# Key chunks of 128 in the memory attention, a two-tile lookahead in the grouped inputs, and projection weights loaded in four parts

### Which function is being tuned?

```python
# layers 0 and 2, on normalised h: memory attention, D = 256, 1500 memory tokens
scores = einsum('bsd,bmd->bsm', h, ctx) / sqrt(D)
scores = where(mask[:, None, :], scores, -1e30)
x = x + einsum('bsm,bmd->bsd', softmax(scores), ctx)
...
# layer 6: 16 query heads and 4 key/value heads of 128
q, k, v = h @ wq, h @ wk, h @ wv
q, k = rms_norm(q, q_norm_w), rms_norm(k, k_norm_w)
q, k = q * cos + rotate_half(q) * sin, k * cos + rotate_half(k) * sin
...                                    # attention over 1500 memory keys and the own 56 keys
x = x + out @ wo
```

### What was edited?

Three stages are edited. Memory attention: keys go in 11 chunks of 128 and one of 92, partition p of chunk c holds key 128c + p, and `cN` is loaded in pieces of one key (1 KB), 11 to a partition, with a second small transfer for the last 92 keys; the probabilities are no longer permuted by the exponential. Grouped inputs: the normalisation goes from one VectorE instruction to 20 ScalarE instructions of one head each; the rotation goes in two groups of heads (0 to 7, 8 to 19), each with its own signal; TensorE and ScalarE run two tiles ahead; VectorE computes the variance of the next tile before it rotates the present one. Grouped projection: its weights come in four transfers of 512 KB, each with its own semaphore.

```diff
 stage_memory_attention
+ROW = 128
+REST = M - (NCH - 1) * ROW
...
-                src = dram["ctx"][b].rearrange("(n p c) d -> p n (c d)", n=NB, p=CH)
-                dst = cN[:, b % 4, :, :].rearrange("p (n c) d -> p n (c d)", n=NB)
-                for p in (slice(0, LONG), slice(LONG, CH)):
-                    sp.dma_start(dst[p], src[p]).then_inc(core.cN_loaded[b % 4].sem, 16)
+                src = dram["ctx"][b]
+                sp.dma_start(cN[:, b % 4, 0:NCH - 1, :], src[0:M - REST].rearrange("(c p) d -> p c d", p=ROW))\
+                  .then_inc(core.cN_loaded[b % 4].sem, 16)
+                sp.dma_start(cN[0:REST, b % 4, NCH - 1, :], src[M - REST:M]).then_inc(core.cN_loaded[b % 4].sem, 16)
...
-                    dve.tensor_copy(probsT[:, 4 * r:4 * r + 4, :],
-                                    ps[0:CH, t % 2, r, :].rearrange("p (c q) -> p c q", q=128))\
-                       .then_inc(sig["ma_probs_dve"].sem, 1)
+                    full = min(4, NCH - 1 - 4 * r)
+                    ins = dve.tensor_copy(probsT[:, 4 * r:4 * r + full, :],
+                                          ps[:, t % 2, r, 0:128 * full].rearrange("p (c q) -> p c q", q=128))
+                    if r == 2:
+                        ins = dve.tensor_copy(probsT[0:REST, NCH - 1, :], ps[0:REST, t % 2, r, 128 * full:128 * full + 128])
+                    ins.then_inc(sig["ma_probs_dve"].sem, 1)
...
-                act.activation(probs[:, t % 2, :].rearrange("q (n c p) -> q n c p", n=NB, p=CH),
-                               ps[:, t % 2, :, 0:W].rearrange("q n (p c) -> q n c p", p=CH),
+                act.activation(probs[:, t % 2, :].rearrange("q (n w) -> q n w", n=NB), ps[:, t % 2, :, 0:W],
...
 stage_grouped_inputs
-        kinds = ((0, 0, HG), (1, HG, HA))
+        halves = ((0, HG // 2), (HG // 2, HA))
...
             make(0)
+            make(1)
             for t in range(NT):
-                if t + 1 < NT:
-                    make(t + 1)
-                pe.wait_ge(sig["gi_rotated"].sem, sig["gi_rotated"].at(t + 1))
+                if t + 2 < NT:
+                    make(t + 2)
                 for c in range(HA // 4):
                     n = t * (HA // 4) + c
+                    pe.wait_ge(sig["gi_rotated"].sem, sig["gi_rotated"].at(2 * t + 1 + (4 * c >= HG // 2)))
...
-            square(0)
-            for t in range(NT):
-                if t + 1 < NT:
-                    square(t + 1)
...
+            def normalise(t):
+                act.wait_ge(sig["rstd_ready"].sem, sig["rstd_ready"].at(t + 1))
+                if t >= 2:
+                    act.wait_ge(sig["gi_rotated"].sem, sig["gi_rotated"].at(2 * (t - 1)))
+                for lo, hi in halves:
+                    for h in range(lo, hi):
+                        ins = act.activation(n_[:, t % 2, h, :, :].rearrange("p a d -> p (a d)"), raw[:, t % 2, h, :],
+                                             ACT.Copy, scale=rstd[:, t % 2, h:h + 1])
+                    ins.then_inc(sig["normed"].sem, 1)
...
+            square(0)
+            square(1)
+            for t in range(NT):
+                normalise(t)
+                if t >= 1:
+                    evacuate(t - 1)      # the copies of L1516 to L1524, as before
+                if t + 2 < NT:
+                    square(t + 2)
+            evacuate(NT - 1)
...
-                dve.tensor_tensor(n_[:, :, :, :].rearrange("p h a d -> p h (a d)"), raw[:, t % 2, :, :],
-                                  spread(rstd[:, :], 2, HDG), ALU.mult).then_inc(sig["normed"].sem, 1)
...
+            def rotate(t, half):
+                lo, hi = halves[half]
+                dve.wait_ge(sig["normed"].sem, sig["normed"].at(2 * t + half + 1))
+                if t >= 2:
+                    dve.wait_ge(sig["turned"].sem, sig["turned"].at((HA // 4) * (t - 1)))
+                r, n = rot[:, t % 2, :, :, :], n_[:, t % 2, :, :, :]
+                for i, first, end in ((0, lo, min(hi, HG)), (1, HG, hi)):
+                    if first >= end:
+                        continue
...                          # the same products, differences and sums, on heads first to end
+            variance(0)
             for t in range(NT):
...
+                if t + 1 < NT:
+                    variance(t + 1)
+                rotate(t, 0)
+                rotate(t, 1)
 stage_grouped_project
-            sp.dma_start(wo[:, :, :], dram["L3_wo"]).then_inc(sig["lin_w"].sem, 16)
+            for j in range(4):
+                sp.dma_start(wo[:, j * part:(j + 1) * part, :], dram["L3_wo"][:, j * part:(j + 1) * part, :])\
+                  .then_inc(loaded[j].sem, 16)
...
-            pe.wait_ge(sig["lin_w"].sem, sig["lin_w"].at(16))
...
+                    if t == 0 and h % part == 0:
+                        pe.wait_ge(loaded[h // part].sem, loaded[h // part].at(16))
```

More of the change, by code:

```diff
@@ L193, in stage_memory_attention @@
     with ExitStack() as st:
-        cN = st.enter_context(nc.sbuf_tensor(tag + "cN", [CH, 4, NCH, D], F32))
+        cN = st.enter_context(nc.sbuf_tensor(tag + "cN", [ROW, 4, NCH, D], F32))
         probs = st.enter_context(nc.sbuf_tensor(tag + "probs", [128, 2, M], F32))
-        probsT = st.enter_context(nc.sbuf_tensor(tag + "probsT", [CH, NCH, 128], F32))
+        probsT = st.enter_context(nc.sbuf_tensor(tag + "probsT", [ROW, NCH, 128], F32))
         mask_u8 = st.enter_context(nc.sbuf_tensor(tag + "mu8", [B, M], U8))
@@ L211, in stage_memory_attention @@
         W = M // NB
+        rows = lambda c: min(ROW, M - c * ROW)
         @block.sync
@@ L267, in _ @@
                     act.wait_ge(sig["ma_read"].sem, sig["ma_read"].at(t))
-                act.activation(probsT[:, 4:8, :], ps[0:CH, t % 2, 1, :].rearrange("p (c q) -> p c q", q=128),
+                act.activation(probsT[:, 4:8, :], ps[:, t % 2, 1, :].rearrange("p (c q) -> p c q", q=128),
                                ACT.Copy).then_inc(sig["ma_probs_act"].sem, 1)
@@ L301, in _ @@
                     for c in range(4 * r, 4 * r + 4):
-                        last = pe.transpose(ps[0:CH, t % 2, r, (c % 4) * 128:(c % 4 + 1) * 128],
-                                            probs[:, t % 2, c * CH:(c + 1) * CH], core.ident[:, :])
+                        n = rows(c)
+                        last = pe.transpose(ps[0:n, t % 2, r, (c % 4) * 128:(c % 4 + 1) * 128],
+                                            probs[:, t % 2, c * ROW:c * ROW + n], core.ident[:, :])
                     last.then_inc(sig["ma_turned"].sem, 1)
@@ L319, in _ @@
                         last = pe.matmul(po[SLOT * j:SLOT * (j + 1), t % 2, 0:D],
-                                         probsT[:, c, SLOT * j:SLOT * (j + 1)], cN[:, b % 4, c, :],
+                                         probsT[0:rows(c), c, SLOT * j:SLOT * (j + 1)], cN[0:rows(c), b % 4, c, :],
                                          start=(c == 0), stop=(c == NCH - 1))
@@ L1438, in stage_grouped_inputs @@
         var = sb("var", [128, HA], F32)
-        rstd = sb("rstd", [128, HA], F32)
-        n_ = sb("n", [128, HA, 2, HALF], F32)
+        rstd = sb("rstd", [128, 2, HA], F32)
+        n_ = sb("n", [128, 2, HA, 2, HALF], F32)
         rot = sb("rot", [128, 2, HA, 2, HALF], F32)
@@ L1502, in square @@
                 if t >= 2:
-                    act.wait_ge(sig["normed"].sem, sig["normed"].at(t - 1))
+                    act.wait_ge(sig["normed"].sem, sig["normed"].at(2 * (t - 1)))
                 act.activation(raw[:, t % 2, :, :], ps[:, :, :], ACT.Copy).then_inc(sig["copied"].sem, 1)
@@ L1510, in square, with evacuate @@
                 act.activation(v[:, t, :], pv[:, :], ACT.Copy).then_inc(sig["gi_v_out"].sem, 1)
-            square(0)
-            for t in range(NT):
-                if t + 1 < NT:
-                    square(t + 1)
+            def normalise(t):
[7 more added lines that the diff above has]
+                    ins.then_inc(sig["normed"].sem, 1)
+            def evacuate(t):
                 for c in range(HA // 4):
@@ L1529, in _ @@
                 pool.wait_ge(sig["var_ready"].sem, sig["var_ready"].at(t + 1))
-                pool.tensor_tensor(rstd[:, :], var[:, :], core.halfneg[:, 0:HA], ALU.pow)\
+                pool.tensor_tensor(rstd[:, t % 2, :], var[:, :], core.halfneg[:, 0:HA], ALU.pow)\
                     .then_inc(sig["rstd_ready"].sem, 1)
@@ new lines, in variance @@
+            def variance(t):
+                dve.wait_ge(sig["squared"].sem, sig["squared"].at(t + 1))
+                if t >= 1:
+                    dve.wait_ge(sig["rstd_ready"].sem, sig["rstd_ready"].at(t))
+                link(dve.tensor_reduce(var[:, :], sq[:, :, :], AX.X, ALU.add))
+                dve.tensor_scalar(var[:, :], var[:, :], 1.0 / HDG, RMS_EPS, ALU.mult, ALU.add)\
+                   .then_inc(sig["var_ready"].sem, 1)
+            def rotate(t, half):
[7 more added lines that the diff above has]
+                        continue
+                    for a in range(2):
```

(24 more changed lines are left out.)

### What did one profiled run look like?

One profiled execution on the slowest core, in us unless ns is written; L12 is line 12 of the kernel. 1 busy time (PEld: TensorE's weight loads), 2 busy tenths in 40 slices (PEclk: granted clock), 3 DMA queues, 4 the chain that ended last, 5 costly groups with the idle time before them and its releaser, 6 DMA issues. The chain is left out here.

```text
span 2753.7 us, 40763 instructions
## 1 busy us (share of the span) xinstructions
PE 2443.1 (89%) x14965; PEld 1555.0 (56%) x14965; DVE 1931.6 (70%) x3290; ACT 1367.7 (50%) x1948; POOL 1057.8 (38%) x673
## 2 busy tenths in 40 slices
PE   5588979959999999999999976669999999999878
PEld 2346758725444444444444323358778778778657
DVE  2336679968888888888888813766766766776546
ACT  0114435503777777777777760434444444444313
POOL 0000047612767676776767660230331232133000
PEclk9798989955999999999999986879999999999989
DMA  9373227695352436344451002010000000000012
GB/s 287 84 180 91 78 78 213 207 162 67 56 64 41 63 46 79 52 53 63 57 63 22 31 28 73 14 52 14 12 24 17 7 24 20 10 18 13 31 44 72
DMA packets 183144, 179.71 MB, mean 65 GB/s; under 512 B 110905, under 2 KB 163240, under 8 KB 179647
## 3 DMA queue, kind: packets, MB, share of 16 engines
q1 hardware_dynamic: 182986, 177.61, 30.9%
HBM read 134.58 MB, written 42.42 MB: 64 GB/s over the span
## 5 line engine op out<-in xcount | busy, mean ns | idle before, releaser
L1338 DVE TENSOR_REDUCE qa_rmax<-qa_pa 128x1 f32<-128x500 f32 x1344 | 823.0, 671 | 142.9 <-PE qa_pa L1240 140.6
L1382 ACT ACTIVATE qa_e<-qa_pb,qa_lnb 125x896 f32<-125x896 f32 x768 | 731.4, 1005 | 233.1 <-PE qa_pb L1272 232.0
L1210 POOL CAST qa_r<-qa_e 125x1792 f16<-125x1792 f32 x384 | 646.2, 1687 | 326.3 <-ACT qa_e L1382 324.9
L1240 PE MATMUL qa_pa<-k_operand,q_operand 48*128 48x500 f32 x1536 | 538.1, 459 | 51.1 <-DMA k_operand<-k_dram 27.3
L1240 PEld LDWEIGHTS qa_pa<-k_operand,q_operand 48*128 48x128 f32 x1536 | 259.5, 196 | 356.4 <-DVE qa_rmax L1338 297.4
L1272 PE MATMUL qa_pb<-q_operand,k_operand 50*125 50x448 f32 x1536 | 401.5, 409 | 4.3 <-ACT qa_e L1382 4.2
L1284 PE MATMUL qa_pv<-qa_e,qa_ones 125*32 125x448 f32 x3072 | 371.3, 555 | 0.9 <-POOL qa_r L1210 0.9
L1706 PE MATMUL ga_ps<-ga_w,ga_ctp 128*125 128x512 f32 x1152 | 297.0, 403 | 12.0 <-DVE ga_ctp L1844 12.0
L1676 POOL TENSOR_TENSOR ga_rstd<-ga_ss,halfneg 125x4 f32<-125x4 f32 x96 | 96.6, 1007 | 521.9 <-DVE ga_ss L1897 520.0
L1706 PEld LDWEIGHTS ga_ps<-ga_w,ga_ctp 128*125 128x125 f32 x1152 | 206.2, 187 | 60.0 <-issue 16.2
L1272 PEld LDWEIGHTS qa_pb<-q_operand,k_operand 50*125 50x125 f32 x1536 | 194.2, 185 | 40.3 <-ACT qa_e L1382 26.0
(11 more groups left out here) (390 smaller groups left out, 3329.0 us busy)
## 6 DMA issues: line engine op xcount, KB each, us to landing
k_operand<-k_dram SPq DMA_DIRECT2D x192, 187.5 KB, 7.0
k_dram<-kv_kT SPq DMA_DIRECT2D x96, 250.0 KB, 3.3
ctxT<-in_ctxT SPq DMA_DIRECT2D x16, 750.0 KB, 17.6
ga_ct<-in_ctxT SPq DMA_DIRECT2D x32, 375.0 KB, 3.2
m0cN<-in_ctx SPq DMA_DIRECT2D x8, 1344.0 KB
m1cN<-in_ctx SPq DMA_DIRECT2D x8, 1344.0 KB
L1w<-in_L1w SPq DMA_DIRECT2D x28, 384.0 KB
v_dram<-kv_kv SPq DMA_DIRECT2D x24, 448.0 KB
```

What stands on the lines that cost most here:

```text
L1210: pool.tensor_copy(r[:, at:at + 4, :], e[:, at:at + 4, :]).then_inc(sem["qa_rounded"], 1)
L1240: last = pe.matmul(pa[:, SLOTS[n % 3], 0:SEG], qop[p:p + PART, hd % QBUF, at:at + 128], kop[p:p + PART, hd % KBUF, u * SEG:(u + 1) * SEG], ...
L1338: dve.tensor_reduce(rmax[:, h // 2 % 2, t, col:col + 1], pa[:, SLOTS[n % 3], 0:SEG], AX.X, ALU.max)\
L1382: act.activation(e[:, at:at + 2, :], pb[0:CH, bank:bank + 2, 0:TQ], ACT.Exp, bias=lnb[0:CH, :])\
```

### How long did it take before?

| quantity | value |
| --- | --- |
| time, median of 3 runs | 2743.07 us (2741.1 to 2744.48) |
| profiled execution: its own time, its span | 2755.43 us, 2753.7 us |
| mean granted TensorE clock | 0.924 |
| first memory attention (matmuls L284 to last L252) | 16.0 to 103.2 us |
| second memory attention | 136.6 to 201.8 us |
| grouped inputs (first matmul L1471 to last copy L1523) | 1710.07 to 1807.0 us |
| grouped projection (load L2030 to last add L2048) | 2605.62 to 2643.7 us |

### What was expected?

Three stages, each bound differently (projection by its weight load, grouped inputs by VectorE, memory attention by loading `cN`), add across barriers: 4.5 + 8 + 10 = 22.5 us, from 2743 to 2721. Range 2703 to 2742 us.

### Did it help?

The kernel now needs 1.2% less time.

The changed kernel takes 2714.72 us (median of 4 runs, 2713.18 to 2720.12); the kernel before, run beside it, 2743.75 us. The ratio is 0.988, with a 95% interval of 0.9856 to 0.9904, which is 26 to 40 us; the medians lie 29 us apart. The profiled execution took 2720.12 us, span 2718.4 us, mean granted clock 0.934. The spans of the two profiled executions differ by 35.3 us, more than the medians, because the profiled execution of before was among its longest (2755.43 us): 17 later runs of that kernel lay between 2741.34 and 2755.23 us.

The account below looks back on a forecast made before the run.

Parts of the forecast that it names:

- the largest one: Memory attention: faster `cN` load, 7 us less in the first stage and 3 us of waiting lost in the second; 10 in the sum.
- small packets at the kernel's start: DMA queue at the start: packets of 0.8 KB on average take 0.050 us each, used to estimate the `cN` packets.
- so pieces of 1 KB should be no slower per byte: Load of `cN`: 1 KB pieces at some 0.055 to 0.06 us, against 0.07 us per KB before.
- it put 7 without saying why: First memory attention: the 12.3 MB of `cN` were expected to need 7 us less.
- matmuls cost the same: Whole kernel: matmuls, transposes and copies were forecast to cost the same as before.
- The prediction's strongest way to a slower kernel: `cN` load: 1 KB packets take 0.11 us, both attention stages grow 25 to 30 us, kernel near 2785 us; slower 0.12.
- The grouped inputs: Normalisation (2.8 us) and GpSimd wait (3.6) leave VectorE, 12 to 13 us a tile remain; stage ends about 8 us earlier.
- The small ScalarE instructions: Grouped inputs: 20 small ScalarE instructions a tile, estimated at 0.22 us each, 4.5 us a tile.
- the forecast 6: Grouped inputs: first rotation begins some 6 us later, behind the variance of tile 1 and the second squaring.
- The projection: Grouped projection: weights in four parts, first matmul about 4 us after issue, a tile's matmuls 7 us; saves 4.5 us.
- The transposes and the extra copy: Memory attention: transposes cost the same; one short extra copy a tile hides behind the first chunks' matmuls.

### Why was the prediction right, and where its reason was wrong?

The time, 2714.72 us, lies inside the forecast range of 2703 to 2742 us and 6 us below the forecast of 2721; the gain was 29 us where 22.5 were forecast. The kernel's parts came out near their forecast sizes, but the largest one did so for a wrong reason, and that was luck.

**The main cause.** The memory keys `cN` load faster because their bulk goes to all 128 partitions in one transfer (the last 92 keys follow in a small one), in place of 112 and 13. Cutting the changed kernel's transfer at partition 112, with the same bytes, 1 KB pieces and arithmetic, took it from 2714.7 to 2764.8 us (one run, with the kernel before at 2748.5 us beside it) and the queue's rate from 331 to 201 GB/s. With the attention edit alone the kernel took 2733.4 us against 2748.6, ratio 0.9946 (0.9928 to 0.9964): half of the 29 us. The grouped inputs (9.3 us) and the projection (3.4 us), read from the traces, are most of the other half; the two together, without the attention edit, measured 2731.8 us, which is 12 to 21 us less than before.

**The attention: right size of a packet, wrong reason.** The prediction said that pieces of 1 KB would take 0.055 to 0.06 us each, against 0.07 us per KB before, because small packets at the kernel's start had taken 0.050 us. The packet did measure 0.054 us, but that was luck. Pieces of 1 KB on the old 112 and 13 partitions took 0.087 us each and the kernel 2755.5 us, no faster than before. Pieces of 4 KB on 128 partitions took 0.151 us, 0.04 us per KB, and the kernel 2705.9 us. So the piece size works the other way, and the step that failed is "so pieces of 1 KB should be no slower per byte": it compared two transfers that differed in layout as well as in piece size. The packets at the start went mostly to 56 partitions, through a queue only 37.9% busy, so nothing in them could tell the two apart. What the diff offered and the prediction passed over was the cut of the old load at partition 112. The gain was 11.3 and 3.3 us where 7 and 3 were forecast. By the prediction's own packet times the 12.3 MB would have needed 13 to 17 us less of the queue (an estimate: 0.286 us for 3.78 KB against 0.055 to 0.06 us for 1 KB, on 16 engines); it put 7 without saying why. And some 2 of the 11.3 us are not waiting at all: the matmuls on `cN` took 23.5 us in place of 25.8, at a granted clock of 0.96 in place of 0.87 over that stage, where "matmuls cost the same" was forecast.

What it is in the layout that slows the load isn't shown. With 16 or 13 partitions from 112 on in a transfer of their own, the rate dipped to 122 and 136 GB/s once per batch, and between the dips the queue moved only 229 and 224 GB/s, against 342 on 128 partitions. No trace here shows which engine serves a partition, so the mechanism stays open.

**The other side.** The prediction's strongest way to a slower kernel was a 1 KB packet of 0.11 us under a full queue, a figure it gives no row for. No run reached it, but 0.090 us was reached, in the kernel cut at partition 112, and that kernel was 16 us slower than before. The risk was real and hung on the layout.

**The grouped inputs: right, with one term mis-sized.** It was forecast that taking the normalisation and the wait for GpSimd off VectorE would save 8 us; the stage is 9.3 us shorter. The small ScalarE instructions were put at 0.22 us each, an estimate with no row behind it; twenty take 5.94 us, 0.30 each. This is 1.5 us more a tile, and it did not show at the start: the first rotation begins 30.5 us into the stage where it began after 26.1, so 4.4 us later and not the forecast 6. A tile took VectorE 12.3 us, as forecast, where it took 18.7. Three such periods would save 19 us; what takes more than half of that back, besides the later start, is an idle stretch of 10.4 us before the last tile's squares, because that tile's projection waits on TensorE behind transposes whose copies ScalarE makes late. The prediction names no such wait, so that its 8 us came so near is partly luck.

**The projection: right, slightly too large.** With its weights in four parts it was forecast to save 4.5 us, and measured 3.4. The first matmul starts 3.7 us after the issue in place of 7.9. Then 0.8 us goes back while the first tile's matmuls run: they take 9.4 us in place of 8.6 (the forecast had a tile at 7 us and the rest of the load no longer than that).

**The transposes and the extra copy** were forecast to add nothing, and don't. The copy of the last 92 keys takes 0.28 us and ends before its matmuls need it; the transposes of 12 chunks take 1.53 us where they took 1.57 (in each of the first three tiles of the first attention).

**What stays open.** The grouped attention, not edited, was 8.6 us shorter in the changed kernel's trace, at a higher granted clock (0.98 to 1.00 where it had been 0.97 for most of the stage). It was as short with the attention edit alone (790.7 us against 798.3), and within 789.7 to 793.1 us in all seven traces of other kernels; the kernel before varies by 14 us between its own runs. No second trace of the kernel before was taken, so whether any of the gain is owed to a systematic shift of the clock isn't settled: the edited stages account for 27.4 us, the medians give 29, and the interval reaches from 26 to 40.

### What carries over to other kernels?

Before the size of the pieces, look at how a load falls on the partitions: send it to all 128 partitions in one transfer where that is possible, and check the queue's GB/s and the time of a packet in a stretch where the queue is full. A chunk of 125 keys looked harmless for TensorE and went with a load cut at partition 112, and that cost the DMA queue a third of its rate at 1 KB pieces (209 against 331 GB/s) and nearly half at 4 KB (221 against 412). Where a remainder is left, reading some bytes twice to fill 128 partitions was cheaper than a narrow transfer (2705.9 us against 2729.1), though neither of these two kernels matched its probabilities to the rows, and what a correct one would have to add wasn't measured. When a prediction takes a rate from another transfer, that transfer must match in layout as well as in size.

### What did the runs show of the hardware?

- A queue counted fully busy said nothing of its rate: at 102 to 113% of 16 engines the load of `cN` moved 201, 209, 221, 331 or 412 GB/s, by partition layout and piece size.
- On 128 partitions, pieces of 4 KB moved at 412 GB/s and pieces of 1 KB at 342 GB/s (331 with a small transfer of 92 partitions in each batch).
- With 1 KB pieces and the cut at partition 112 the rate swung once per batch: 229 and 122 GB/s with 16 partitions behind the cut, 224 and 136 GB/s with 13.
- A transfer on 119 partitions kept the 16 engines busy for only 45.5% of the time and moved 176 GB/s (1.06 MB in 6 us), at 0.160 us a packet against 0.157 on 128 partitions.
- Twenty ScalarE copies of 128 x 128 with a scale per partition took 5.94 us, 0.30 us each, though one of them is listed at 0.39 us: the records of neighbours overlap.
- The same unedited 576 matmuls took 410 or 423 ns each in two executions (the changed kernel and the one before), at a granted clock, after the stage's first 50 us, of 0.98 to 1.00 or, for most of the time, 0.97.
- Where the first attention waited 12.1, 2.8 and 0 us for `cN`, its granted clock was 0.87, 0.96 and 0.96 and a matmul on `cN` took 433, 404 and 397 ns; the stage (94.6, 83.3 and 78.1 us) shortened by more than the wait.
